# Four passes ahead of a loop put into one block, and four behind it into another

## What was changed

`passes` takes a list of kinds, one (a, b, c, nxt, store) for each pass, and emits them all in one block. The count at which a pass begins is now the sum, over the passes before it in the block, of the steps of the stages that each has. A wait for the pass before is left out where that sum is 0. The passes -1, 0, 1, 2 become one call and one block, and so do 63, 64, 65, 66; the six meetings and clears between them are gone. The loop's body still has 30 full passes. SyncE's waits at the end of a block are written as a loop over the transfers' names.

```diff
-        def counted(nth):
-
-            return {name: nth * n for name, n in TOTALS.items()}
-
-        def passes(first, a, b, c, nxt=True, store=True, reps=1):
-            turns = ...
+        def counted(kinds):
+
+            return {name: sum(steps(name, *kind) for kind in kinds) for name in STAGES}
+
+        def passes(first, kinds):
+            a = b = c = nxt = store = turns = None
+
+            def enter(nth):
+
+                nonlocal a, b, c, nxt, store, turns
+                a, b, c, nxt, store = kinds[nth]
+                turns = ...
+                return first + nth, counted(kinds[:nth])
...
-                    for nth in range(reps):
-                        i, at = first + nth, counted(nth)
+                    for nth in range(len(kinds)):
+                        i, at = enter(nth)
...
-                                elif s == 0 and nth:
+                                elif s == 0 and at["kept"]:
                                     sp.wait_ge(ready["kept"], at["kept"])
...
-                        if nth < reps - 1:
-                            continue
-                        if nxt:
-                            sp.wait_ge(ready["kerg"], at["kerg"] + 16 * RIN)
...
+                    done = counted(kinds)
+                    for name in MOVES:
+                        if done[name]:
+                            sp.wait_ge(ready[name], done[name])
...
-                                    if nth and p < WSLOTS:
+                                    if p < WSLOTS and at["first_matrices"]:
...
-        passes(-1, False, False, False, store=False)
-        passes(0, True, False, False, store=False)
-        passes(1, True, True, False, store=False)
-        passes(2, True, True, True, store=False)
+        full = (True, True, True, True, True)
+        passes(-1, [(False, False, False, True, False), (True, False, False, True, False), (True, True, False, True, False),
+                    (True, True, True, True, False)])
         with nc.Fori(3, IMAGES - ROUND, ROUND) as i:
-            passes(i, True, True, True, reps=ROUND)
-        passes(IMAGES - 1, True, True, True, nxt=False)
-        passes(IMAGES, False, True, True, nxt=False)
-        passes(IMAGES + 1, False, False, True, nxt=False)
-        passes(IMAGES + 2, False, False, False, nxt=False)
+            passes(i, [full] * ROUND)
+        passes(IMAGES - 1, [(True, True, True, False, True), (False, True, True, False, True), (False, False, True, False, True),
+                            (False, False, False, False, True)])
+
+def steps(name, a, b, c, nxt, store):
+
+    total = sum(table.get(name, 0) for table, on in ((NEXT, nxt), (CONV, a), (MIX, b), (FEED, c), (OUT, store)) if on)
+    return total + (16 if name == "x_loaded" and a and nxt else 1 if name == "rw_step" and (a or nxt) else 0)
```

More of the change, by code:

```diff
@@ L287, in _ @@
                     step(dve.tensor_copy(b2q[l][:], bq8[0:C, l, NQ:NQ + 1]))
-        names = list(TOTALS)
+        names = list(STAGES)
         sems = [ctx.enter_context(nc.semaphore(n)) for n in names]
@@ L334, in hidden_bank @@
             return PC if l == 1 and n == 1 else PD
-        def counted(nth):
-            return {name: nth * n for name, n in TOTALS.items()}
-        def passes(first, a, b, c, nxt=True, store=True, reps=1):
-            turns = [("C", 0)] + [("E", j) for j in (4, 5, 6, 7)] + [("C", q) for q in range(1, 6)] \
-                + [("R", 0)] + [("C", q) for q in range(6, NQUAD)] + [("E", j) for j in FIRST]
-            turns = [u for u in turns if (nxt if u[0] == "R" or u[0] == "E" and u[1] in FIRST else a)]
+        def counted(kinds):
[5 more added lines that the diff above has]
+                a, b, c, nxt, store = kinds[nth]
+                turns = [("C", 0)] + [("E", j) for j in (4, 5, 6, 7)] + [("C", q) for q in range(1, 6)] \
+                    + [("R", 0)] + [("C", q) for q in range(6, NQUAD)] + [("E", j) for j in FIRST]
+                turns = [u for u in turns if (nxt if u[0] == "R" or u[0] == "E" and u[1] in FIRST else a)]
+                return first + nth, counted(kinds[:nth])
             def bank(kind, n):
@@ L469, in free @@
                                 pe.wait_ge(ready["kept"], at["kept"] + emptied(*turns[u - 2]))
-                            elif nth:
+                            elif at["kept"]:
                                 pe.wait_ge(ready["kept"], at["kept"])
@@ L478, in conv @@
                                 if dx == 0:
-                                    if nth and p in (0, 4):
+                                    if p in (0, 4) and at[f"rows_moved{p // 4}"]:
                                         pe.wait_ge(ready[f"rows_moved{p // 4}"], at[f"rows_moved{p // 4}"])
-                                    if nth and p < WSLOTS:
+                                    if p < WSLOTS and at["first_matrices"]:
                                         pe.wait_ge(ready["first_matrices"], at["first_matrices"] - WSLOTS + p + 1)
@@ L531, in excite @@
                                 pe.wait_ge(ready["dw_out"], at["dw_out"] + 1)
-                                if nth:
+                                if at["attn_out"]:
                                     pe.wait_ge(ready["attn_out"], at["attn_out"])
@@ L866, in keep @@
                                     act.wait_ge(ready["conv_pe"], at["conv_pe"] + 2 * n + 2)
-                                    if nth and n < ASLOTS:
+                                    if n < ASLOTS and at[f"acc_moved{n + NQUAD - ASLOTS}"]:
                                         act.wait_ge(ready[f"acc_moved{n + NQUAD - ASLOTS}"], at[f"acc_moved{n + NQUAD - ASLOTS}"])
@@ L874, in keep @@
                                     blk = n // 2
-                                    if nth and n in (4, 6):
+                                    if n in (4, 6) and at[f"rows_moved{n // 2 - 2}"]:
                                         act.wait_ge(ready[f"rows_moved{n // 2 - 2}"], at[f"rows_moved{n // 2 - 2}"])
@@ L889, in silu_conv @@
                                 rows = LAST if last else 128
-                                if last and nth:
+                                if last and at["acc_moved8"]:
                                     act.wait_ge(ready["acc_moved8"], at["acc_moved8"])
@@ L982, in _ @@
                         if store:
-                            if nth:
+                            if at["ffn1_y"]:
                                 act.wait_ge(ready["ffn1_y"], at["ffn1_y"])
@@ L1160, in scale_projections @@
                             dve.wait_ge(ready["se_tanh"], at["se_tanh"] + 1)
-                            if nth:
+                            if at["wpw"]:
                                 dve.wait_ge(ready["wpw"], at["wpw"])
@@ L1184, in route @@
                                 dve.wait_ge(ready["rw_step"], at["rw_step"] + 3)
-                                if nth:
+                                if at["kerg"]:
                                     dve.wait_ge(ready["kerg"], at["kerg"])
@@ L1200, in layer0_out @@
                             dve.wait_ge(ready["pw"], at["pw"] + r + 1)
-                            if nth:
+                            if at["x_shifted"]:
                                 dve.wait_ge(ready["x_shifted"], at["x_shifted"])
@@ L1496, in _ @@
                                 gp.wait_ge(ready["l0_out"], at["l0_out"] + 2)
-                            if nth:
+                            if at["x_loaded"]:
                                 gp.wait_ge(ready["x_loaded"], at["x_loaded"])
@@ new lines, in build, with per_stage @@
+        passes(IMAGES - 1, [(True, True, True, False, True), (False, True, True, False, True), (False, False, True, False, True),
+                            (False, False, False, False, True)])
+def per_stage(text):
+    return {s.split("*")[0]: int((s + "*1").split("*")[1]) for s in text.split()}
+NEXT = per_stage("""expand*5 kept*5 rw_step*2 pooled router_h router_relu router_logits logits_read logits*3 rw_exp rows_moved0*128
+rows_moved1*128 first_matrices*6 kerg*128 kern*4""")
+CONV = per_stage("""expand*4 kept*13 conv_pe*18 acc_moved0*16 acc_moved1*16 acc_moved2*16 acc_moved3*16 acc_moved4*16 acc_moved5*16 acc_moved6*16
@@ new lines @@
+acc_moved7*16 acc_moved8*32 rows_moved2*128 rows_moved4*128 matrices*12 wpw*4 x_shifted""")
+MIX = per_stage("""dw_out se_h se_z se_logit se_biased se_tanh wps pw*2 l0_out*2 gn_step*4 gn_moments gn_group gn_negvar gn_rstd*2 gn_out
+v_turned vT*2 v_step*5 v_rstd*4 v_shift xn_t*2 xn_back xn*2 xln_t xln_back ln_out*2 sims*7 sim*7 top*7 top_shifted top_exp
+top_sum top_log top_bias picked*7 soft*7 prob*7 prob_turned*7 pT*7 agg*7 enh*2 enh_x l1_h*2 l1_relu*2 l1_y l1_out fn_turned
+fn_step*3 fn_rstd*2 fn_scaled fn_scaled_act fn_back fn_normed*2 f_h*2 hA folded*6 spectrum*4 mix_r*2 mix_i*2 sums*4
@@ new lines @@
+rectified*4 differences*4 mixed*4 projected*2 U*2 inverse*2 shifted odd_k*2 sides*4 attn_out*2""")
```

(10 more changed lines are left out.)

## The computation

```python
x = L0_conv(x)                 # per-image mix of 4 experts' 5x5 depthwise kernels, 96 -> 576 -> 96 channels, gated
x = x + L1_conv(_gn(x))        # each pixel: top 8 of its 7x7 window by cosine, softmax, weighted sum, small MLP
t = _to_tokens(x)              # 784 tokens x 96
t = t + L2_attn(_ln_t(t))      # real FFT over tokens, diagonal mix with relu, inverse FFT
t = t + L2_ffn(_ln_t(t))       # MLP, operands rounded to an 8-bit float
t = t + L3_attn(_ln_t(t))      # 6 heads, no softmax
t = t + L3_ffn(_ln_t(t))       # MLP, operands rounded to an 8-bit float
x = _from_tokens(t, x)
```

## Where the time went without the edit

| | |
|---|---|
| median of 3 runs | 6609.43 us (6603.54 to 6613.01) |
| the profiled execution | 6598.47 us, its span 6596.4 us |
| TensorE (PE) busy | 6265.0 us, 95% |
| VectorE (DVE) busy | 4390.2 us, 67% |
| ScalarE (ACT) busy | 3614.3 us, 55% |
| GpSimd (POOL) busy | 2423.5 us, 37% |
| `hR<-h1p`, row moves of 106 KB, x1024 | 2.3 us from issue to landing |
| granted TensorE clock, mean | 0.982 |

### Its profile

How to read it: one execution, slowest core, us unless ns; L and a number is a source line. 1 busy time by engine, 2 the same in 40 slices (tenths; PEclk the granted TensorE clock), 3 DMA queues, 4 the chain that set the end, 5 groups by cost and what they waited for, 6 DMA issues and landing times. The chain is left out here.

```text
span 6596.4 us, 130244 instructions
## 1 busy us (share of the span) xinstructions
PE 6265.0 (95%) x47744; PEld 4326.6 (66%) x47744; DVE 4390.2 (67%) x14119; ACT 3614.3 (55%) x8525; POOL 2423.5 (37%) x2576
## 2 busy tenths in 40 slices
PE   4899999999999999999989999999999999999986
PEld 3666666666666666666666666666666666666664
DVE  1567666676667667667666676676677666666664
ACT  2455555555555555555555555555555555555553
POOL 3333343343343343343333433433433333333420
PEclk9999999999999999999999999999999999999996
DMA  4232332332332332332332332332332332333320
GB/s 100 50 75 60 69 79 60 69 79 60 69 79 60 69 79 60 69 79 60 69 73 55 77 75 56 77 76 55 77 77 54 77 73 58 77 67 63 78 44 6
DMA packets 775593, 443.58 MB, mean 67 GB/s; under 512 B 383985, under 2 KB 762115, under 8 KB 774946
## 3 DMA queue, kind: packets, MB, share of 16 engines
q1 hardware_dynamic: 774946, 435.15, 31.3%
HBM read 23.76 MB, written 19.27 MB: 7 GB/s over the span
## 5 line engine op out<-in xcount | busy, mean ns | idle before, releaser
L1486 POOL TENSOR_TENSOR wmat<-c_diag,kerg 128x320 f32<-128x320 f32 x2304 | 2073.9, 933 | 2643.5 <-issue 1230.4
L491 PE MATMUL PA<-hR,wmat 128*64 128x196 f32 x23040 | 2203.9, 335 | 75.8 <-PEq L1517 59.2
L491 PEld LDWEIGHTS PA<-hR,wmat 128*64 128x64 f32 x23040 | 1539.5, 136 | 696.9 <-issue 426.2
L554 PE MATMUL PB<-accC,wps 128*96 128x448 f32 (+3 forms) x1280 | 477.5, 515 | 16.0 <-DVE wps L1163 16.0
L871 ACT ACTIVATE accR<-PA 128x392 f32<-128x392 f32 x576 | 286.0, 497 | 335.9 <-PE PA L491 326.6
L520 PE MATMUL PA<-xcur,c_exp_w 96*128 96x392 f32 x1024 | 432.2, 538 | 7.6 <-ACT h1p L881 1.3
L881 ACT ACTIVATE h1p<-PA,bn 128x392 f32<-128x392 f32 x512 | 338.4, 677 | 175.6 <-PE PA L520 169.4
L1505 POOL TENSOR_TENSOR v<-enh,x 96x784 f32<-96x784 f32 x64 | 120.1, 1877 | 787.5 <-DVE enh L1380 787.5
L937 ACT ACTIVATE room<-PD 128x784 f16<-128x784 f32 x320 | 262.8, 821 | 256.2 <-PE PD L458 256.2
L1342 DVE TENSOR_TENSOR big<-PC,c_mask 112x308 f32<-112x308 f32 (+2 forms) x448 | 200.4, 447 | 304.2 <-PE PC L699 304.2
L554 PEld LDWEIGHTS PB<-accC,wps 128*96 128x96 f32 (+1 forms) x1280 | 192.0, 165 | 307.0 <-issue 207.9
(11 more groups left out here) (229 smaller groups left out, 11340.7 us busy)
## 6 DMA issues: line engine op xcount, KB each, us to landing
hR<-h1p SPq DMA_DIRECT2D x1024, 106.0 KB, 2.3
hR<-h1p SPq DMA_DIRECT2D x512, 212.0 KB, 4.9
accC<-accR SPq DMA_DIRECT2D x512, 196.0 KB, 3.5
hR<-h1x SPq DMA_DIRECT2D x512, 53.0 KB, 4.5
kerg<-kernp SPq DMA_DIRECT2D x512, 50.0 KB, 2.4
xcur<-in_x SPq DMA_DIRECT2D x64, 294.0 KB, 5.1
out_dram<-xw SPq DMA_DIRECT2D x64, 294.0 KB, 6.3
accC<-accR SPq DMA_DIRECT2D x128, 98.0 KB, 2.6
```

Of the source, the lines that this page charges most:

```text
L491: ins = pe.matmul(PA[64 * t:64 * t + 64, bank("C", q), p % 2 * CW:(p % 2 + 1) * CW], wmat[:, p % WSLOTS, t, dx].rearrange("p c r -> p (c r ...
L554: m = pe.matmul(PB[0:C, r, 0:ACOL[r]], wps[0:kept, n, :], data, start=(n == 0), stop=(n == NB - 1))
L1486: m = gp.tensor_tensor(wmat[:, p % WSLOTS, t], cst["diag"][:].unsqueeze(1).unsqueeze(3).to_broadcast([128, K5, GC, ROUT]), taps.unsqueeze( ...
```

## On the chip

The edit hardly moved the run time (-0.47%).

| | before | after |
|---|---|---|
| median of 5 runs, us | 6609.43 | 6574.37 (6570.59 to 6579.66) |
| ratio | | 0.9953, 95% interval 0.9942 to 0.9964 |
| span of the profiled execution, us | 6596.4 | 6572.1 |
| PE busy, us | 6265.0 | 6268.9 |

The interval is a gain of 24 to 38 us. The two profiled executions differ by 24.3 us. TensorE's busy time is not shorter (6268.9 us after 6265.0); what is shorter is the time in which it stands.

The account below looks back on a forecast made before the run. The prediction took TensorE to bound the kernel inside its passes, busy for 95% of the span. 20 us in front and 6.5 behind the loop sum to 26.5 of 6609.4: 6583 us, 8 times in 10 between 6573 and 6596.

Parts of the forecast that it names:

- Where the gain lies: The change acts only where a block ends, at six of ten meetings; the loop of 60 passes stays.
- The front: Three meetings ahead of the loop: 6.9 us won at the third, 6 to 7 at each earlier one, 20 us.
- What holds the meeting: Third meeting ahead of the loop: GpSimd builds matrices until 238.39 and the meeting lets go 1.2 us later.
- The tail: Behind the loop: 3 and 2 us at two waits of TensorE, 1.5 us ahead of the last store, 6.5 us.
- The clock: TensorE's clock may stay low after the shorter stops in front; nothing given for it.
- The other way round: Longer blocks or renumbered counts disturb the loop's code delivery, 0.5 us a pass, to 6613 us; slower by over 0.2%: 0.02.

## Afterwards

### Why the prediction was right, and which step was not

**The main cause.** At the end of a block all engines meet, and TensorE stood there until SyncE had issued and drained transfers that the next products did not need. Over the three meetings in front of the loop its idle time fell from 38.2 to 17.0 us, and from SyncE's first row move to the first product it is now 6.9 to 7.2 us instead of 13.8 to 14.4. With the second half of the row moves put behind otherwise untouched bare meetings, two of the three idle times fell to those of the changed kernel, 7.88 and 5.51 us. Over all three places that made 10.7 of the 21.2 us, the largest part. The drain makes 5.2 us and the clear with its second meeting 3.6 us, as two kernels showed that left the clear out and then the drain too (38.20, 34.59 and 29.41 us idle). The last 1.7 us went only with the meetings themselves, nearly all at the third.

**Where the gain lies.** It was said to lie at the six removed meetings alone. With the new counting and all eight passes in blocks of their own the kernel took 6603.36 us against 6604.21, ratio 0.9998 (0.9989 to 1.0007). With only the four passes in front joined it was 25.9 us faster, with only the four behind joined 8.5. This held.

**The front, forecast 20 us.** The forecast took TensorE to wait only for the half of the next image's rows that its first products read, 7.4 us behind the first move at the third meeting, 6.9 us ahead of the old start, and 6 to 7 us to be won at the two others. The trace gives 7.22 us there and 7.28, 6.78 and 7.14 us won, in order: 21.2. This held at the meetings; 17.0 us of it reached the loop, and the clock took most of the rest.

**What holds the meeting.** The prediction pointed at GpSimd, which at the third meeting builds matrices until 238.39 us, 1.2 us before the meeting lets go. This step was wrong, though the sum did not hang on it. With the drain and the clear left out TensorE went on at 73.50 and 236.76 us while GpSimd was busy until 74.39 and 238.79; it followed SyncE's last issue by 0.91 to 0.92 us in all three cases. In the kernel before, TensorE goes on 3.9, 3.5 and 4.0 us behind SyncE's last issue, but 2.1, 3.3 and 1.2 us behind GpSimd's last matrix: that the matrices end shortly before the third meeting is chance.

**The tail, forecast 6.5 us.** The three places behind the loop give 3.3, 2.0 and 1.6 us where 3, 2 and 1.5 were taken. This held, though 5.1 us of the 6.9 are left at the end of this execution.

**The clock.** It was said that it might stay low after the shorter stops, and nothing was given for it. It was not neutral in the profiled execution: 3.3 us were lost in the second pass, nearly all where some 32 matmuls ran at a granted clock of 0.56 and not 1.00, that is mostly at 1.2 GHz and not 2.4. The page "TensorE: Matmul & The Clock Gate" of the Trainium skill, section "What's actually happening", says that a gate sets the clock to one of these two levels by how busy the engine has been. The traces agree with two levels: the same work, some 32 matmuls, took 7.49 us at a granted clock of 0.50 with only the tail joined, and 4.37 us at 1.00 with only the front joined. The idle time just before it was 2.42 to 2.45 us in all of them. Since the drop came in a kernel whose front is that of before and stayed away in one whose front is that of the changed kernel, the shorter stops neither bring it by themselves nor are needed for it; what decides it is not shown.

**The other way round.** Longer blocks or renumbered semaphores were to disturb the loop by 0.5 us a pass. That would be 30 us. The loop's 60 passes took 5973.2 us before and 5971.1 after, so it did not happen.

**The size.** 26.5 us were forecast, in a range of 13 to 36, and 35.1 were measured between the medians of five runs each, with an interval of 24 to 38. So 6574.37 us lies near the lower edge of the range, 8.6 us under the forecast time. The places found in the trace sum to 21.2 + 6.9 = 28.1 us, which is inside the interval, and the profiled pair differs by 24.3. The pair is 11 us closer than the medians because the profiled execution of the kernel before, 6598.47 us, was faster than all five of its measured runs, while that of the changed kernel was its median. Five traces give a steadier reading. The loop began at 350.95, 353.79 and 354.29 us with four blocks in front of it, and at 333.95 and 329.11 us with one: 21.5 us less on the mean. The part behind it took 272.2, 273.3 and 273.4 us with four blocks, and 267.1 and 266.1 with one: 6.4 us less. Together that is 27.9 us, beside the 26.5 that were forecast. The loop itself, whose work is the same in all kernels, took from 5971.1 to 5983.8 us in eight traces. The 7 us by which 35.1 exceeds 28.1 are less than this spread, and no stretch is known in which the change would win them; in a later comparison the kernel before took 6604.21 us over 23 runs, 5.2 less than in the first five. The changed kernel was not measured beside those, so it is not shown that all 7 us are spread.

"DMA: Bandwidth & Descriptors" of the Trainium skill, section "Rules for kernel authors", advises to issue a transfer early and to wait on its semaphore late. The kernel before waited at each block's end for all moves, also for those that the next products did not need yet, and taking that wait away left 5.2 us less idle time at three places (34.59 to 29.41 us); the traces agree.

### What to carry to other kernels

The price of a meeting is the time from the moment the next work could start to the moment the last engine arrives, and each engine's list has to be read for it, here the transfer issues above all: eight issues at 0.64 us that the next products did not need held TensorE for 10.7 us at three meetings, the drain and the clear together for 8.8. Where a meeting must stay, move issues that the next work doesn't need yet behind it; at the three meetings in front that won 10.7 of the 12.4 us of idle time which separate these bare meetings from a single block. And a gain of 0.4% needs more than five runs if its size is to be known, as single executions of one kernel here spread over 9 to 16 us.

### What was not expected of the hardware

A meeting at the end of a block let the others go on while GpSimd was still computing: TensorE started 0.9 us and 2.0 us before GpSimd's last matrix was done (73.50 against 74.39, and 236.76 against 238.79). In a third kernel, with half of SyncE's moves behind the meeting, TensorE started at 222.38 us, when GpSimd had just begun its last six instructions on the matrices, which ran from 221.38 to 226.64. This was seen with blocks that ask for no drain of GpSimd.
